# Layer 3 of a GNN kernel with its columns on partitions: z turned to rows by block transposes on VectorE and permuted weights, in place of TensorE transposes

## The edit

Layer 3 now has its weights stationary and the nodes moving, as the other layers have, so a chunk k of z comes out with 128 columns on partitions and 512 nodes along the free axis, in the same two banks. The columns of a chunk are not consecutive ones: partition 32f + a of chunk k holds column 128f + 32k + a, which the weights w3 and w4 and the bias b3 are permuted for when they are loaded and split. VectorE turns each 32x32 block of the bank in one instruction (`flip_z`) and writes the four chunks side by side to `z_out`, so that 128 consecutive columns of one node lie together there. The store of z is four transfers per tile with runs of 128 elements, where it was one with runs of 2048. The relu, upper part and lower part of layer 3 work in the bank of z itself, and the TensorE transposes are gone, as is their bank; layer 1 alternates between the two freed banks. Relu, split and layer 4 of a chunk follow one chunk behind layer 3, on each engine ahead of the work on layers 1 and 2, and the outputs of a tile are finished one step earlier, so the node loop has one step less and the last pieces of the edge work move into the tail.

```diff
...
@@ -154,11 +155,11 @@
         X, Y, O, HB, OB = banks[0:4], banks[4:6], banks[6:8], banks[6], banks[7]
-        ZTB, Z = banks[1], banks[2:4]
+        Z = banks[2:4]
...
-            return X[c] if isinstance(n, int) and n == 0 else X[0]
+            return X[c] if isinstance(n, int) and n == 0 else X[c % 2]
...
@@ -221,6 +222,14 @@
+        def natural(columns):
+
+            return columns.rearrange("p (f k a) -> p f k a", f=4, k=KC)
+
+        def by_chunk(columns):
+
+            return columns.rearrange("p (k f a) -> p f k a", f=4, k=KC)
+
         def apart(engine):
...
@@ -241,8 +254,12 @@
                 body(i + 1, 1 - LOOP0 % 2)
-            for i in range(LOOP1, T + 3):
+            for i in range(LOOP1, T + 2):
                 body(i, i % 2)
+
+        def behind(i, c):
+
+            return (i - 1, c - 1) if c > 0 else (i - 2, KC - 1)
@@ -316,8 +333,9 @@
-        LATE_OWN = {"gather": {0: TE2 - 2, 4: TE2 - 1}, "add": {1: TE2 - 3, 2: TE2 - 2, 6: TE2 - 1},
-                    "store": {2: TE2 - 3, 3: TE2 - 2, 7: TE2 - 1}}
+        LATE_OWN = {"gather": {0: TE2 - 3, 3: TE2 - 2, 6: TE2 - 1},
+                    "add": {0: TE2 - 4, 2: TE2 - 3, 5: TE2 - 2, 8: TE2 - 1},
+                    "store": {1: TE2 - 4, 3: TE2 - 3, 6: TE2 - 2, 9: TE2 - 1}}
...
@@ -487,7 +505,8 @@
                     wait(dve, t_tr_ps, e - 1)
-                    dve.tensor_tensor(f_pre[r1 % 2], Y[r1 % 2][:, :], f_z[r1], ALU.add).then_inc(t_pre, 1)
+                    dve.tensor_tensor(by_chunk(f_pre[r1 % 2]), natural(Y[r1 % 2][:, :]), natural(f_z[r1]), ALU.add)\
+                       .then_inc(t_pre, 1)
                 if t_exists(s):
@@ -613,10 +632,15 @@
             def store_z(n, q):
-                sp.wait_ge(z_copied, SUB * (n + 1))
+                sp.wait_ge(z_flipped, KC * (n + 1))
                 if isinstance(n, int) and n == T - 1:
-                    sp.wait_ge(z_stored[1 - q], filled(T - 2, 1 - q))
-                sp.dma_start(node_rows(z_table, n), z_out[:, q, :]).then_inc(z_stored[q], 16)
+                    sp.wait_ge(z_stored[1 - q], z_filled(T - 2, 1 - q))
+                base = N - ROWS if isinstance(n, int) and n == T - 1 else n * ROWS
+                for f in range(4):
+                    rows = z_table[bass.ds(base, ROWS), f * P:(f + 1) * P]
+                    sp.dma_start(rows.rearrange("(g b j) c -> b j g c", b=Q, j=SUB),
+                                 z_out[f * Q:(f + 1) * Q, q, :].rearrange("b (j g c) -> b j g c", j=SUB, g=4))\
+                      .then_inc(z_stored[q], 16)
@@ -644,8 +668,8 @@
                     load_agg(i + 3, 1 - q)
-                if exists(i - 3):
-                    store_out(i - 3, 1 - q)
+                if exists(i - 2):
+                    store_out(i - 2, q)
                 own_part(sp, general_case, own_store, i - 6, q)
...
@@ -800,17 +824,32 @@
                     act.dma_start(w_raw[n], table).then_inc(w_loaded[n], 16)
+                elif n == 4:
+                    for f in range(4):
+                        act.dma_start(w_raw[n][f * Q:(f + 1) * Q, :].rearrange("a (k n) -> a k n", k=KC),
+                                      table[f * P:(f + 1) * P, :].rearrange("(k a) n -> a k n", a=Q))\
+                           .then_inc(w_loaded[n], 16)
                 else:
...
             def split_w(n):
-                act.wait_ge(w_loaded[n], 16)
-                act.activation(w_hi[n][:, :], w_raw[n], ACT.Copy).then_inc(w_split, 1)
+                act.wait_ge(w_loaded[n], 64 if n == 4 else 16)
+                if n == 3:
+                    for k in range(KC):
+                        last = act.activation(by_chunk(w_hi[n][:, k * H:(k + 1) * H]), natural(w_raw[n][:, k * H:(k + 1) * H]),
+                                              ACT.Copy)
+                else:
+                    last = act.activation(w_hi[n][:, :], w_raw[n], ACT.Copy)
+                last.then_inc(w_split, 1)
...
                 rows = table.shape[0] // P
-                act.dma_start(b_nat[at:at + rows, :], table.rearrange("(c p) -> c p", p=P)).then_inc(biases_loaded, 16)
+                if at == 2 * KC:
+                    act.dma_start(b_nat[at:at + rows, :].rearrange("k (f a) -> k f a", f=4),
+                                  table.rearrange("(f k a) -> k f a", f=4, k=KC)).then_inc(biases_loaded, 16)
+                else:
+                    act.dma_start(b_nat[at:at + rows, :], table.rearrange("(c p) -> c p", p=P)).then_inc(biases_loaded, 16)
             act.wait_ge(pool_const, 3)
@@ -887,14 +926,14 @@
-            def relu_3(n, f):
-                act.wait_ge(zT_ps, KC * n + f + 1)
-                act.activation(ZTB[:, :], ZTB[:, :], ACT.Relu, bias=b3_col[:, f:f + 1]).then_inc(r3_ready, 1)
-
-            def upper_3(n, f):
-                act.wait_ge(r3_ready, KC * n + f + 1)
-                wait(act, l4_ps, KC * n + f - 1)
-                act.activation(a3_hi[:, f % 2, :], ZTB[:, :], ACT.Copy).then_inc(a3_hi_ready, 1)
+            def relu_3(n, k):
+                act.wait_ge(z_flipped, KC * n + k + 1)
+                act.activation(Z[k % 2][:, :], Z[k % 2][:, :], ACT.Relu, bias=b3_col[:, k:k + 1]).then_inc(r3_ready, 1)
+
+            def upper_3(n, k):
+                act.wait_ge(r3_ready, KC * n + k + 1)
+                wait(act, l4_ps, KC * n + k - 1)
+                act.activation(a3_hi[:, k % 2, :], Z[k % 2][:, :], ACT.Copy).then_inc(a3_hi_ready, 1)
@@ -906,11 +945,15 @@
                 for c in range(KC):
-                    if c == 1 and exists(i - 3):
-                        bias_4(i - 3)
+                    n, k = behind(i, c)
+                    if exists(n):
+                        relu_3(n, k)
+                        upper_3(n, k)
                     if exists(i + 1):
...
                         upper_1(i + 1, c, 1 - q)
+                    if c == 1 and exists(i - 2):
+                        bias_4(i - 2)
                     if c == 2:
@@ -919,13 +962,7 @@
                         bias_2(i, c)
-                    if exists(i - 2):
-                        relu_3(i - 2, c)
-                    if exists(i):
                         exp_2(i, c)
-                    if exists(i - 2):
-                        upper_3(i - 2, c)
-                    if exists(i):
                         upper_2(i, c, q)
@@ -1012,8 +1049,14 @@
                 dve.wait_ge(w_split, n)
-                dve.tensor_tensor(w_lo[n][:, :], w_raw[n], w_hi[n][:, :].bitcast(F32), ALU.subtract)\
-                   .then_inc(w_low, 1)
+                if n == 3:
+                    for k in range(KC):
+                        part = slice(k * H, (k + 1) * H)
+                        last = dve.tensor_tensor(by_chunk(w_lo[n][:, part]), natural(w_raw[n][:, part]),
+                                                 by_chunk(w_hi[n][:, part].bitcast(F32)), ALU.subtract)
+                else:
+                    last = dve.tensor_tensor(w_lo[n][:, :], w_raw[n], w_hi[n][:, :].bitcast(F32), ALU.subtract)
+                last.then_inc(w_low, 1)
@@ -1126,15 +1169,15 @@
-            def copy_z(n, j, q):
-                dve.wait_ge(z_ps, SUB * n + j + 1)
-                wait(dve, zT_ps, KC * (n - 1))
-                wait(dve, z_stored[q], filled(n, q) - 16)
-                dve.tensor_copy(z_out[:, q, j * H:(j + 1) * H], Z[j % 2][:, :]).then_inc(z_copied, 1)
-
-            def low_3(n, f):
-                dve.wait_ge(a3_hi_ready, KC * n + f + 1)
-                dve.tensor_tensor(a3_lo[:, f % 2, :], ZTB[:, :], a3_hi[:, f % 2, :].bitcast(F32), ALU.subtract)\
+            def flip_z(n, k, q):
+                dve.wait_ge(z_ps, KC * n + k + 1)
+                wait(dve, z_stored[q], z_filled(n, q) - 64)
+                dve.transpose(z_out[:, q, :].rearrange("p (g k a) -> p g k a", k=KC, a=Q)[:, :, k, :],
+                              Z[k % 2][:, :].rearrange("p (g a) -> p g a", a=Q)).then_inc(z_flipped, 1)
+
+            def low_3(n, k):
+                dve.wait_ge(a3_hi_ready, KC * n + k + 1)
+                dve.tensor_tensor(a3_lo[:, k % 2, :], Z[k % 2][:, :], a3_hi[:, k % 2, :].bitcast(F32), ALU.subtract)\
                    .then_inc(a3_lo_ready, 1)
...
@@ -1163,22 +1207,22 @@
                         edge_part(dve, general_case, edge_bias, o, 1 - q)
-                        if exists(i + 2):
-                            low_hT(i + 2, q)
                     if c == 3:
                         edge_part(dve, general_case, edge_low, o, 1 - q)
-                        if exists(i - 3):
-                            add_res(i - 3, 1 - q)
+                    if exists(n):
+                        low_3(n, k)
+                    if exists(i + 1):
+                        low_1(i + 1, c, 1 - q)
+                    if c == 2 and exists(i + 2):
+                        low_hT(i + 2, q)
                     if exists(i):
...
                     if c == 3:
+                        if exists(i - 2):
+                            add_res(i - 2, q)
```

(61 more changed lines are left out.)

## The program it belongs to

```python
N, E, D_IN, H, D_OUT = (50000, 12500, 128, 512, 128)      # E: edges, sorted by dst
def _gin_agg(x, edge_index):
    src, dst = edge_index
    return x + segment_sum(x[src], dst, num_segments=N)

h = maximum(_layernorm(x), 0.0)
h = _gin_agg(h, edge_index)
h = maximum(h @ w1 + b1, 0.0) @ w2 + b2                   # w1 128x512, w2 512x512
h = elu(h)
h2 = _gin_agg(h, edge_index)
out = x + maximum(h2 @ w3 + b3, 0.0) @ w4 + b4            # w3 512x512, w4 512x128
```

## Where the time went without the edit

| | kernel before |
|---|---|
| median of three runs | 3394.09 us |
| the profiled execution | 3391.17 us, its span 3389.2 us |
| TensorE (PE) busy | 3289.6 us, 97% |
| VectorE (DVE) busy | 2082.4 us, 61% |
| ScalarE (ACT) busy | 2132.2 us, 63% |
| GpSimd (POOL) busy | 1431.6 us, 42% |
| chain that ended last | PE 95%; of it L1263 32%, L1253 32%, L1195 12%, L1280 8%, L1271 5% |
| mean granted clock of TensorE | 0.993 of full speed |
| DMA | 388.78 MB in 196844 packets, mean 115 GB/s |

### Profiler output for the unedited kernel

How to read it: one execution, slowest core, us unless ns; L and a number is a source line. 1 busy time by engine, 2 the same in 40 slices (tenths; PEclk the granted TensorE clock), 3 DMA queues, 4 the chain that set the end, 5 groups by cost and what they waited for, 6 DMA issues and landing times.

```text
span 3389.2 us, 57981 instructions
## 1 busy us (share of the span) xinstructions
PE 3289.6 (97%) x16279; PEld 2719.3 (80%) x16279; DVE 2082.4 (61%) x4457; ACT 2132.2 (63%) x3827; POOL 1431.6 (42%) x1294
## 2 busy tenths in 40 slices
PE   2999999999999999999999999999999999997998
PEld 2788888888888888888888888888888888885998
DVE  4556666566666666666666666666566665545997
ACT  3666666666666666666666666666666666653443
POOL 4433443344434443344334433443344433323776
PEclk9999999999999999999999999999999999998999
DMA  4222333233332333233323332333233322225896
GB/s 133 64 94 88 103 114 113 92 99 114 113 98 92 114 113 103 89 112 113 107 91 106 114 112 88 103 114 113 92 99 114 104 90 85 95 80 196 266 265 196
DMA packets 196844, 388.78 MB, mean 115 GB/s; under 512 B 26666, under 2 KB 77892, under 8 KB 184222
## 3 DMA queue, kind: packets, MB, share of 16 engines
q1 hardware_dynamic: 154212, 305.93, 26.1%
q0 software_dynamic: 39200, 76.39, 9.6%
q10 hardware_dynamic: 3354, 5.58, 0.5%
HBM read 189.31 MB, written 199.20 MB: 115 GB/s over the span
## 4 chain that ended last, share of the span: by engine, by line
PE 95%; issue 1%; DMA 1%; POOL 1%; DVE 1%; ACT 1%; ACTq 0%; SPq 0%; POOLq 0%; DVEq 0%
PE bank L1263 32%; PE bank L1253 32%; PE bank L1195 12%; PE bank L1280 8%; PE bank L1271 5%; PE bank L537 3%; PE bank L527 1%; PE bank L1288 1%; PE bank L1237 1%; PE bank L1223 0%; DMA agg_table<-e_sum,rep_all 0%; DMA own<-in_x,dst_all 0%; ACTq L804 0%; DMA nat_i<-in_src 0%; PE bank L1222 0%
## 5 line engine op out<-in xcount | busy, mean ns | idle before, releaser
L760 POOL TENSOR_TENSOR h_lo<-h,h_hi 128x512 fp32r<-128x512 f32 x392 | 505.0, 1288 | 1709.5 <-ACT h_hi L888 1709.5
L1112 DVE TENSOR_TENSOR a_lo<-bank,a_hi 128x512 fp32r<-128x512 f32 x392 | 271.2, 692 | 716.6 <-ACT a_hi L874 716.6
L1263 PE MATMUL bank<-w_hi,h_hi 128*128 128x512 f32 x1568 | 652.7, 416 | 0.0
L1263 PE MATMUL bank<-w_lo,h_hi 128*128 128x512 f32 x1568 | 619.7, 395 | 0.0
L1263 PE MATMUL bank<-w_hi,h_lo 128*128 128x512 f32 x1568 | 619.2, 395 | 0.0
L1253 PE MATMUL bank<-a_hi,w_lo 128*128 128x512 f32 x1568 | 617.1, 394 | 0.0
L1253 PE MATMUL bank<-a_hi,w_hi 128*128 128x512 f32 x1568 | 617.0, 393 | 0.0
L1253 PE MATMUL bank<-a_lo,w_hi 128*128 128x512 f32 x1568 | 616.6, 393 | 0.0
L878 ACT ACTIVATE bank<-bank,b_cols 128x512 f32<-128x512 f32 x392 | 257.8, 658 | 300.5 <-PE bank L1253 300.5
L883 ACT ACTIVATE ex<-ex 128x512 f32<-128x512 f32 x392 | 247.7, 632 | 291.4 <-DVE ex L1119 291.4
L1126 DVE SCALAR_TENSOR_TENSOR h<-ex,bank 128x512 f32<-128x512 f32 x392 | 269.9, 688 | 256.3 <-ACT ex L883 256.3
(11 more groups left out here) (159 smaller groups left out, 6130.4 us busy)
## 6 DMA issues: line engine op xcount, KB each, us to landing
z_table<-z_out SPq DMA_DIRECT2D x98, 1024.0 KB, 4.6
own_table<-own SPq DMA_DIRECT2D x98, 320.0 KB, 2.2
x_in<-in_x SPq DMA_DIRECT2D x98, 256.0 KB, 4.6
agg_in<-agg_table SPq DMA_DIRECT2D x98, 256.0 KB, 6.1
x_res<-in_x SPq DMA_DIRECT2D x98, 256.0 KB, 6.7
out<-x_res SPq DMA_DIRECT2D x98, 256.0 KB, 2.0
z_out<-own_table SPq DMA_DIRECT2D x98, 256.0 KB
agg_table<-zeros SPq DMA_DIRECT2D x88, 256.0 KB, 2.3
```

Source lines behind the costliest of these rows:

```text
L760: pool.tensor_tensor(h2_lo[:, q, c, :], h2[:, c % 2, :], h2_hi[:, q, c, :].bitcast(F32), ALU.subtract)\
L1112: dve.tensor_tensor(a1_lo[:, q, c, :], L1B(n, c)[:, :], a1_hi[:, q, c, :].bitcast(F32), ALU.subtract)\
L1263: last = pe.matmul(Z[j % 2][:, :], H2[a][:, q, k, j * P:(j + 1) * P], W[3][b][:, k * H:(k + 1) * H], start=(k == 0 and m == 0), stop=(k == ...
```

## Expected

The prediction took TensorE to bound the kernel: 3394 - 172 (transposes) - 5 (one step fewer) = 3217 us, plus 10 us for the exchange of ScalarE and VectorE, gave 3227 us, with 3200 to 3305 us eight times in ten.

## Measured

The kernel now needs 5.9% less time.

The changed kernel takes 3191.15 us (median of four runs, 3189.81 to 3194.36) against 3392.64 us for the kernel before (median of four, 3388.59 to 3394.37): a ratio of 0.9414 with a 95% interval of 0.9401 to 0.9427, or 201.5 us off.

What follows compares the result with a forecast made beforehand.

Steps and rivals of the forecast that it cites:

- What bounds the kernel: In the steady stretch of the node loop, TensorE is busy the whole time, ScalarE two thirds and VectorE six tenths.
- The transposes' price: In the node loop, each group of four TensorE transposes has 0.44 us in the chain; 392 groups are 172 us.
- The sum, "3217 us, with steps near 28.9 us": Whole kernel: 3394 less 172 for the transposes and 5 for the loop's end gives 3217 us, 7.2 us per chunk.
- 10 us for the exchange of ScalarE and VectorE: Added to the time because chunks that also have norm or edge work have little room: 6.5 us plus hand-overs against 7.2.
- The block transpose at an estimated 0.7 us: On z, a 128x512 block transpose replaces the 681 ns copy; no row priced it, so 0.7 us was estimated.
- The store of z in pieces of 512 bytes: Even at three times its 4.6 us it stays off the path, since the buffer comes round only after two steps.
- The 5 us from one step fewer: At the node loop's end, where TensorE idled 22 of 130 us, one step fewer saves 5 us despite more tail work.

## Review

### Why the prediction was wrong in its size

The change made the kernel 201.5 us faster (3392.64 to 3191.15 us, ratio 0.9414). The main cause is that 16 TensorE transposes of 128x128 per tile of 512 nodes are gone from an engine that was busy without a gap: with transposes of the same size and number put back, and layer 1 in one bank again as they need it, the changed kernel took 3365.49 us (one run), 174.3 us more. The rest is the new roles of layer 3's operands, the activations h2 and the weights w3: with h2 as the stationary operand (the one loaded ahead of each matmul) and w3 as the moving one, as before the change and with nothing else altered, it took 3217.52 us, 26.4 us more. Together that is 200.7 of the 201.5 us, and in the length of a step, from the start of one tile to the next, 1.80 and 0.25 us of 2.06.

- **What bounds the kernel: right.** The prediction said that TensorE is busy the whole time in the steady stretch, so that what leaves it leaves the end. The page after shows 1000.00 us busy of 1000, and a step of 28.62 us instead of 30.68.
- **The transposes' price: right.** It took 0.44 us per group of four from the chain, 172 us for 392 groups; the run that put them back measured 174.3 us, and 1.80 us in a step against four times 0.44.
- **The sum, "3217 us, with steps near 28.9 us": this is the step that failed.** It took layer 3 as costing the same in either orientation, because its matmuls stay the same in number and shape. The step was 28.62 us. Twelve matmuls of layer 3 took 2.79 to 2.81 us in the chain with h2 stationary and w3 moving, and take 2.75 us with the roles exchanged; one chunk in four of layer 2 went from 2.80 to 2.75 us. With small parts of layers 1 and 4 that is 0.30 us per step, 28 us in the 93 full steps, a term of the sum that was set to zero. Putting the roles back brought back 0.25 of the 0.30. The hint was in the trace before: layers 2 and 3 have twelve matmuls of one shape each, and the one with moving weights was at 2.79 to 2.81 us in every chunk of a step, the other at 2.75 in three of four.
- **10 us for the exchange of ScalarE and VectorE: not lost, the second term that missed.** ScalarE and VectorE hand layer 2's values to and fro for its elu, and the block transpose stands in that series. The prediction reckoned 6.5 us and some hand-overs per chunk against 7.2. ScalarE was busy 5.14 us per chunk (0.719 of 7.15) and waited 0.86 us for the min and 0.76 us for the elu, 6.8 us in all, so the sum was fair; but TensorE never waited for it in the steady stretch. With the block transpose done twice, the kernel took 3226.41 us, 35 us more: of the 2.4 us added to a step only 0.35 showed, and TensorE lost it around the two small matmuls of the edge work, not in the twelves of layers 2 and 3, which stayed at 2.75 us. Some 2.1 us per step were absorbed, and the allowance should have been nearer nothing.
- **The block transpose at an estimated 0.7 us: right.** It takes 714 ns for 128x512, the copy took 681. The Trainium skill, in "Vector Engine (DVE) Microarchitecture Reference", section 3.8, says that the transposing front end sustains one element per cycle per lane. The trace shows no single cycles, but it fits: turning the blocks cost 33 ns, 5%, over a plain copy of the same shape.
- **The store of z in pieces of 512 bytes: right that it is off the path.** Packets rose from 196844 to 389766, and no wait of TensorE in the steady stretch came of it.
- **The 5 us from one step fewer: not seen.** Of the 392 groups of transposes, 20 lie outside the 93 full steps and are worth 8.8 us, so with the 5 us some 14 us should have come off there. The profiled executions gained 4.6 us. From the start of step 97, the first that has no layer 1, to the first transfer of the tail the time fell from 61.4 to 53.4 us; the tail grew from 291.6 to 294.5 us, as edge work moved into it. The front of the loop, up to the start of step 4, gave nothing (184.9 us before, 185.4 after), although two of its steps lost their transposes. One thing that stands against them there: TensorE now waits 4.24 us for the lower part of layer 3's first chunk, and from 109 to 117 us, as that wait ends, the granted clock was 0.57 of the full 2.4 GHz on average, so it was at 1.2 GHz for most of that time, with matmuls 0.43 us apart instead of 0.23. The front before had waits of its own too (1.65, 1.71 and 2.68 us between 80 and 97 us, and a granted clock of 0.72 from 96 to 102 us), so the front's balance is not taken apart by any run. In the medians, what the transposes and the roles leave for everything else is 0.8 us.

```profile
110.20 0.79 PE L1316 MATMUL bank<-a_hi,w_hi 128*128 128x512 f32 x1 [4.24 <-DVE a_lo L1180]
110.79 0.63 PE L1316 MATMUL bank<-a_lo,w_hi 128*128 128x512 f32 x1
111.22 0.63 PE L1316 MATMUL bank<-a_hi,w_lo 128*128 128x512 f32 x1
...
116.30 0.39 PE L1297 MATMUL bank<-a_hi,w_hi 128*128 128x512 f32 x1
116.53 0.40 PE L1297 MATMUL bank<-a_lo,w_hi 128*128 128x512 f32 x1
```

In this timeline of TensorE after the change (start us, us, what, idle time before and its releaser), the wait stands at the end of the first row. The starts are 0.43 us apart behind it (110.79 to 111.22) and 0.23 us at the end (116.30 to 116.53).

The account in spans, 3389.2 to 3192.6 us: 192.0 us from steps 4 to 96 (93 steps, each 2.06 us shorter or a little more; 163.7 of it the transposes, 28 the faster matmuls), 8.0 from step 97 to the tail, less 2.9 for the tail and 0.5 for the front, which is 196.6.

From the forecast to the measured time: 3227 us, less 26.4 for the roles, less 10 for the allowance, less 2.3 for the transposes (174.3 for 172), plus 4.2 for the 5 us of which 0.8 came, less 1.4 for the median of the kernel before (3392.64 for 3394), is 3191 us. The small terms are within what single runs differ by; the first two are what put the time below the range.

### What to carry to other kernels

On an engine that is busy without a gap, a piece of work taken away is worth what the chain of waits gives it (0.44 us per group here), not the sum of its instructions' durations (four times 0.27 us in the trace before). That price times the count, 172 us, came within 3 us of what was measured. Compare the chain's time per matmul of the groups that the change leaves in number but alters in operands: 2% between two layers with matmuls of one shape was worth 26 us here, about a seventh of what the transposes were worth. Before making an allowance for two engines that hand work to and fro, compare their work and waits with the time that the bottleneck takes: here 6.8 of 7.15 us per chunk cost nothing. Then look for the work that stands late in their order and that the bottleneck needs; here it was the small edge work, not the layers, that ran late first. And where work leaves both the loop and its edges, do not count a shorter edge a second time.

### What the runs showed of the hardware that was not expected

The pace of back-to-back 128x512 matmuls on split f32 values depended here on which tile is stationary (loaded ahead of the matmul) and which moves: 2.75 us for twelve (0.229 us each) with weights stationary and activations moving, 2.80 us (0.233) the other way round. It showed in layer 3, and again in layer 2 when its roles were swapped (3225.84 us for the kernel, one run). With both operands from layer 3's activations h2, or both from its weights w3, it was 2.73 to 2.74 us, so neither tile is slow by itself. It depends on addresses too: with the h2 tiles moved to another place within the partition the same roles took 2.75 to 2.77 us, and a step of the loop 28.74 us instead of 28.87. The slower pace can also carry on into matmuls behind it whose own operands are fast, but does not always. Before the change it reached one chunk in four of layer 2 (2.80 us), the one with no short matmuls in between; with the roles of layer 3 put back in the changed kernel that chunk took 2.75 us. With layer 2's roles swapped, two of the four chunks of layer 3 right behind it took 2.80 us and the other two 2.76. What decides it is open. The Trainium skill, in "TensorE: Matmul & The Clock Gate", in the step-by-step part of "What happens when you issue a matmul", says that TensorE has two independent read ports, and that loading the next weights takes no read bandwidth from the running matmul. By that alone one would expect no difference by roles or addresses; the one measured here is small, 0.05 us in 2.75, but it repeats in every step, and the measurement decides. What in the chip makes it stays open: no run separated the reading of the weights from that of the moving tile for one pair of addresses.
